# Attention numerators evicted by ScalarE instead of VectorE, and three threshold blocks loaded and summed before the main loop

## The diff under test

ScalarE takes the copy of the numerators: it stands between the two exponentials of the steps g % 8 == 1, and a semaphore of ScalarE replaces that of VectorE. The loads of the first three W1 blocks are issued with x's chunks 10, 12 and 14, and their six half-block sums stand behind the last normalisation, ahead of the copy of K's last tile and of the loop. The remaining 26 sums of W1 are spread four to three steps, over steps 0 to 18; those of W2 stand one step earlier.

```diff
-GAM_AT = {}
+GAM_AT = {-1: list(range(2 * GR))}
+for _i in range(2 * NGAM - 2 * GR):
+    GAM_AT.setdefault((3 * _i) // 4, []).append(2 * GR + _i)
 for _i in range(2 * NGAM):
-    GAM_AT.setdefault((5 * _i) // 8, []).append(_i)
-for _i in range(2 * NGAM):
-    _g = 21 + (9 * _i) // 8
+    _g = 20 + (9 * _i) // 8
...
     def sync_program(e):
+        def for_threshold(i):
+            src = (w1d if i < NGAM else w2d)[256 * (i % NGAM):256 * (i % NGAM + 1), :]
+            if i >= GR:
+                e.wait_ge(v_gam, 2 * (i - GR + 1))
+            e.dma_start(out=gam[i % GR][:], in_=src.rearrange("(b p) n -> p b n", p=128)
+                        ).then_inc(d_gam[i % GR], 16)
...
+            if tc >= KC - 2 * GR and tc % 2 == 0:
+                for_threshold((tc - KC) // 2 + GR)
...
                 if j == 0 and itp >= 1:
-                    e.wait_ge(v_n, itp)
+                    e.wait_ge(a_n, itp)
...
+        def numerators(itp):
+            e.wait_ge(p_pv, (itp + 1) * KC)
+            if itp >= 2:
+                e.wait_ge(v_s, itp - 1)
+            e.activation(out=un[itp % 2][:], in_=bank(4), func=AF.Copy).then_inc(a_n, 1)
...
             if g < NGR:
                 exps(0, g)
-                if den_at(g) is not None:
-                    ln_den(den_at(g))
+            if g >= 9 and g % 8 == 1:
+                numerators(g // 8 - 1)
+            if den_at(g) is not None:
+                ln_den(den_at(g))
+            if g < NGR:
                 exps(1, g)
...
-        def numerators(itp):
-            e.wait_ge(p_pv, (itp + 1) * KC)
-            e.tensor_copy(out=un[itp % 2][:], in_=bank(4)).then_inc(v_n, 1)
...
+        for i in GAM_AT[-1]:
+            absolute_sum(i)
         out_of_psum(("K", 0, TS - 1))
         for g in range(NGR + 2):
...
-            if g >= 9 and g % 8 == 1:
-                numerators(g // 8 - 1)
```

More of the change, by code:

```diff
@@ L143, in block_after @@
     return None
-STAGE = []
+STAGE = [("gam", i // 2) for i in GAM_AT[-1] if i % 2 == 0]
 for _g in range(NGR + 2):
@@ L291, in build_nc @@
     a_sg, a_lnv, a_rs, a_xn, a_v = sem("a_sg"), sem("a_lnv"), sem("a_rs"), sem("a_xn"), sem("a_v")
-    a_exp, a_ln, a_rc, a_u = sem("a_exp"), sem("a_ln"), sem("a_rc"), sem("a_u")
+    a_exp, a_n, a_ln, a_rc, a_u = sem("a_exp"), sem("a_n"), sem("a_ln"), sem("a_rc"), sem("a_u")
     v_c, v_sg, v_st, v_mv, v_xh = sem("v_c"), sem("v_sg"), sem("v_st"), sem("v_mv"), sem("v_xh")
-    v_u, v_n, v_s, v_t = sem("v_u"), sem("v_n"), sem("v_s"), sem("v_t")
+    v_u, v_s, v_t = sem("v_u"), sem("v_s"), sem("v_t")
     v_f, v_q = sem("v_f"), sem("v_q")
@@ L320, in sync_program @@
                 e.dma_start(out=b2r[:], in_=b2d[:]).then_inc(d_b2, 16)
+            if tc >= KC - 2 * GR and tc % 2 == 0:
+                for_threshold((tc - KC) // 2 + GR)
         for kind, i in STAGE:
             if kind == "gam":
-                src = (w1d if i < NGAM else w2d)[256 * (i % NGAM):256 * (i % NGAM + 1), :]
                 if i >= GR:
-                    e.wait_ge(v_gam, 2 * (i - GR + 1))
-                e.dma_start(out=gam[i % GR][:], in_=src.rearrange("(b p) n -> p b n", p=128)
-                            ).then_inc(d_gam[i % GR], 16)
+                    for_threshold(i)
             else:
@@ L561, in last_den @@
             if k == 0:
-                e.wait_ge(v_n, NITP)
+                e.wait_ge(a_n, NITP)
                 e.wait_ge(v_q, n + 2)
@@ L878, in attended @@
             e.wait_ge(a_rc, itp + 1)
-            e.wait_ge(v_n, itp + 1)
+            e.wait_ge(a_n, itp + 1)
             e.tensor_tensor(out=s_of[hp][:, qs * 512:(qs + 1) * 512], in0=un[itp % 2][:],
```

## The program it belongs to

```python
def _quantize(W):
    gamma = jnp.mean(jnp.abs(W))
    return jnp.clip(jnp.round(W / (gamma + EPS)), -1.0, 1.0)

xn = _layernorm(x)                                   # x: (8, 2048, 1024)
# attention: 16 heads of 64, mask pmask times the scores
q, k, v = (xn @ W.T for W in (Wq, Wk, Wv))
s = softmax((q @ k.T) * scale * pmask) @ v
# feed-forward with weights in {-1, 0, 1}
h = relu(xn @ _quantize(W1).T + b1)                  # 4096 wide
g = silu(h @ _quantize(W2).T + b2)
return x + s * g
```

## The kernel as it stood

| | before |
|---|---|
| time, median of 3 runs | 951.98 us (951.96 to 967.76) |
| profiled execution: its own time | 950.57 us |
| its span on the slowest core | 948.9 us |
| TensorE (PE) busy | 897.5 us, 95% |
| VectorE (DVE) busy | 743.5 us, 78% |
| ScalarE (ACT) busy | 657.9 us, 69% |
| exponentials (L684) | 512 of 1023 ns |
| numerators (L844, DVE) | 32, median 684 ns |
| ScalarE's copy of 128x512 from PSUM in the same stretch (L702) | 16 of 599 ns |
| x chunk of 512 KB, issue to landing | median 4.4 us |
| W1 block of 1 MB, issue to landing | median 6.5 us |

### One profiled run, no edit

How to read it: one execution, slowest core, us unless ns; L and a number is a source line. 1 busy time by engine, 2 the same in 40 slices (tenths; PEclk the granted TensorE clock), 3 DMA queues, 4 the chain that set the end, 5 groups by cost and what they waited for, 6 DMA issues and landing times.

```text
span 948.9 us, 34454 instructions; the slowest of 8 cores (943.0 to 948.9 us)
## 1 busy us (share of the span) xinstructions
PE 897.5 (95%) x13428; PEld 558.8 (59%) x13428; DVE 743.5 (78%) x1077; ACT 657.9 (69%) x777; POOL 27.4 (3%) x54
## 2 busy tenths in 40 slices
PE   2899887999899999999999999999999999999997
PEld 1447565665466666666666666666666665444443
DVE  3859889999778888877777888788777888632677
ACT  2568666887687877788888778778888875133322
POOL 0000000000000000000000000000000000100500
PEclk9999899999999999999999999999999999999999
DMA  9488795655221121111111211211101111531794
GB/s 211 149 216 264 221 295 148 224 184 183 72 58 48 46 48 47 47 37 35 48 47 36 58 47 47 47 47 46 37 25 47 47 47 47 162 128 67 198 326 165
DMA packets 30716, 100.84 MB, mean 106 GB/s; under 512 B 3680, under 2 KB 3680, under 8 KB 30304
## 3 DMA queue, kind: packets, MB, share of 16 engines
q1 hardware_dynamic: 20800, 75.56, 23.9%
q0 software_dynamic: 5152, 14.68, 7.3%
q10 hardware_dynamic: 4608, 8.39, 2.4%
HBM read 96.52 MB, written 8.39 MB: 111 GB/s over the span
## 4 chain that ended last, share of the span: by engine, by line
PE 84%; DVE 7%; issue 4%; DMA 2%; ACT 1%; DVEq 0%; SPq 0%; ACTq 0%
PE PS L375 43%; PE PS L366 15%; PE PS L506 12%; PE PS L531 11%; DVE arena L817 3%; DMA arena<-xP 2%; PE PS L551 2%; PE PS L462 1%; DVE arena L862 1%; DVE arena L757 1%; ACT arena L684 1%; PE PS L424 1%; DVE arena L769 0%; DVE arena L788 0%; PE PS L453 0%
## 5 line engine op out<-in xcount | busy, mean ns | idle before, releaser
L375 PE MATMUL PS<-arena 64*64 64x512 bf16 x8128 | 691.4, 379 | 10.2 <-DVE arena L788 2.8
L684 ACT ACTIVATE arena<-PS 128x1024 bf16<-128x1024 f32 x512 | 512.9, 1023 | 107.4 <-PE PS L506 102.5
L375 PEld LDWEIGHTS PS<-arena 64*64 64x64 bf16 x8128 | 403.5, 107 | 143.8 <-issue 21.7
L531 PE MATMUL PS<-arena 64*64 64x512 bf16 x2048 | 316.5, 379 | 12.7 <-DVE arena L844 9.5
L506 PE MATMUL PS<-arena 64*64 64x512 bf16 x2048 | 303.7, 378 | 0.2
L862 DVE TENSOR_TENSOR arena<-arena 128x1024 bf16<-128x1024 bf16 x256 | 174.6, 683 | 24.7 <-ACT arena L684 24.7
L531 PEld LDWEIGHTS PS<-arena 64*64 64x64 bf16 x2048 | 125.2, 107 | 54.1 <-issue 25.3
L506 PEld LDWEIGHTS PS<-arena 64*64 64x64 bf16 x2048 | 120.5, 106 | 53.3 <-issue 28.7
L366 PE MATMUL PS<-arena 128*128 128x512 bf16 x656 | 147.8, 379 | 0.0
L366 PEld LDWEIGHTS PS<-arena 128*128 128x128 bf16 x656 | 64.0, 98 | 77.7 <-issue 0.8
L869 DVE TENSOR_TENSOR arena<-arena 128x1024 bf16<-128x1024 bf16 x128 | 88.6, 692 | 13.4
(11 more groups left out here) (49 smaller groups left out, 375.6 us busy)
## 6 DMA issues: line engine op xcount, KB each, us to landing
arena<-w1b SPq DMA_DIRECT2D x16, 1024.0 KB, 6.5
arena<-w2b SPq DMA_DIRECT2D x16, 1024.0 KB, 5.6
arena<-w1b SPq DMA_DIRECT2D x32, 512.0 KB, 4.1
arena<-w2b SPq DMA_DIRECT2D x32, 512.0 KB, 3.3
arena<-xP SPq DMA_DIRECT2D x16, 512.0 KB, 4.4
arena<-xT POOLq DMA_DIRECT2D x32, 256.0 KB, 10.1
outT<-arena ACTq DMA_DIRECT2D x32, 256.0 KB, 4.2
arena<-wvb POOLq DMA_DIRECT2D x2, 1024.0 KB, 14.4
```

The lines of the kernel that those rows point to most:

```text
L375: mm = e.matmul(bank(BANK[u])[64 * m:64 * m + 64, :], stationary[c][rows, 64 * m:64 * m + 64], moving[c][rows, :], start=(r == 0 and c == ...
L531: mm = e.matmul(bank(4)[64 * hh:64 * hh + 64, :], vt[rows, col:col + 64], pt[g % PR][rows, 1024 * k + 512 * hh:1024 * k + 512 * hh + 512], ...
L684: e.activation(out=pt[g % PR].rearrange("p (k h c) -> p k h c", k=2, h=2)[:, :, r, :], in_=PS[:, 1024 * r:1024 * r + 1024].rearrange("p (k ...
```

## On the chip

Change in run time: +1.8%.

The changed kernel takes 969.44 us (median of 4 runs, 968.29 to 1005.1) against 951.97 us before (median of 4 runs, 951.80 to 967.76): 1.0184 times as long, 95% interval 1.0161 to 1.0207. It is slower by 17 us, where 941 us was predicted.

The account below looks back on a forecast made before the run. TensorE is nearly full from 300 us; between 80 and 300 us it has holes while VectorE is busy. So 952 - 13 (10 relief, 3 clock) + 2 (ScalarE's copies, late chunk) = 941 us, 8 times in 10 between 931 and 950 us.

Parts of the forecast that it names:

- the late chunk: First stage, x's last chunks: 3 MB loaded beside them may make a chunk come late, costing 1 us.
- ScalarE's copy: Main loop: ScalarE's 0.6 us copies mostly fit between its exponentials; 1 us charged in steps that also evict feed-forward units.
- The relief in the early loop: Early loop, 80 to 300 us: about 13 us of work leaves VectorE, of which 10 us becomes TensorE time.
- The clock's term: Early main loop: 3 us gained because holes no longer pull the granted clock down.
- The strongest other way: x's chunks wait 3 us per block, ScalarE costs 0.3 us in 32 rounds; near 955 us, no chance of its own.

## Review

### Why the prediction was wrong

**The main cause.** The three 1 MB blocks that are loaded among x's last chunks hold back the last chunk: it lands 15.0 us after its issue, where it took 3.4 us on the same core before. TensorE then stands idle for 5 to 8 us at a time (the hole) and falls to half clock (1.2 GHz), and the loop begins 11.0 us later (core 0). That alone would have been paid for by the early loop, which, with less work on VectorE, is 12.4 us shorter. What follows the hole isn't paid for: on some pairs of cores the clock, back at 1.00 (2.4 GHz) for some 5 us, goes to 0.81, between its two levels, for about 161 us (the stretch). Such a core needs 228.0 us for steps 0 to 72 against 215.3 us on one without it, and the slowest core sets the time. Of the 17 us, 4 to 5 are on every core and 12 to 13 are this stretch. With extra matmuls in the hole and nothing else altered, side by side on one chip, nine of ten runs took 955.2 to 959.5 us, while nine of ten runs of the changed kernel took 967 to 970 us.

On a core without the stretch the terms add up: 11.0 us for the late chunk and 5.4 us for ScalarE's copy, less the 12.4 us, make 4.0 us, and its span grew by 4.1 us. The prediction had 1 + 1 - 13 = -11 us, and no term for the stretch.

**The relief in the early loop was sized right in sum.** The prediction counted 10 us from the six sums and the copies that leave VectorE's list in the crowded early loop, and 3 us for a clock that holes no longer pull down. Steps 0 to 72 went from 227.7 to 215.3 us on a core without the stretch: 12.4 us. With the copy moved alone it was 5.6 us, with loads and sums moved alone 7.8 us (219.9 us). Not all of it is relief: with the loads alone moved, which takes nothing from VectorE, the same steps were 3.8 us shorter on this core, and 1.1 us on the mean of the eight. How the rest divides into the 10 and the 3 us wasn't measured.

**The late chunk was sized wrong: 1 us predicted, 11.0 us measured.** This step failed first. The prediction added 3 MB to the 179 GB/s of the 20 us in question and set that against 281 GB/s, a mean over 20 us. But the order on the queue counts, not the mean: the last chunk was issued 3 us behind a block twice its size, and beside V's weights. Nor did it see that VectorE's list puts the statistics of a chunk ahead of the normalising of the one before, so that one late chunk holds up two. With the loads alone moved step 0 ended 10.0 us later; with the loads alone put back it ended at 70.8 us (70.8 to 73.4 us on the eight cores), as in the kernel before (69.9 to 73.0 us).

**ScalarE's copy was sized wrong: 1 us predicted, 5.4 us measured.** The early loop gives it back, but steps 72 to 255 go from 499.0 to 504.4 us, and by the same amount (504.3 us) with the copy moved alone. That the 22 us taken from VectorE buy little from 300 us on was right; that the same copies cost little on ScalarE wasn't. TensorE was busy for 299.0 of the 300 us from 300 to 600 us, so a second exponential that starts 0.6 us later has no slack to hide in: 3.0 us of new waits in 16 pieces stand at the denominators' matmul behind the copy, and 0.5 us in 3 more; all 19 end 0.25 to 0.34 us after that exponential. Of the 5.4 us, 1.8 us stand in no listed wait.

**The clock's term left out the new hole.** The prediction had 3 us come back from fewer holes in the loop. In the loop that was the right way: on one core without the stretch TensorE was at half clock for 3.4 us of steps 0 to 72, where it was 13.6 us before. But the prediction didn't ask what a new hole ahead of the loop does. It costs twice: at half clock eight matmuls take 3.45 us instead of 1.89 us as work resumes, and the 0.81 behind it costs 13 us.

**The strongest other way was the right one, but short.** It had x's chunks wait 3 us for each of the three blocks, 9 us, and ScalarE cost 0.3 us a round, with 955 us. Measured were 11.0 us, most of it at the last chunk, and 0.23 us a round (5.4 us over the 23 rounds from step 72 on). The ordinary cores of the changed kernel came near 955 us (spans up to 954.3 us); the stretch at 0.81, which the profile of the kernel before doesn't have, makes the rest.

**What stays open.** What sets the stretch off isn't settled. It came without a hole ahead of the loop, too: in five of nine runs with the loads put back, on a chip where none of 22 runs of the kernel before showed it, and in 12 of 23 runs of the kernel before on another chip. In the profile with the loads put back, and in all others that show it, TensorE had come back from half clock 4.1 to 7.7 us earlier; but many cores came back from half clock without it. And chips differ: five runs of the changed kernel with VectorE's copy showed none on one chip, and seven of eight did on another. So what the change costs on a chip depends on how often the kernel before has the stretch there, too.

### What to carry to other kernels

Before a load is put "beside" another, look at what the displaced transfer holds up, in order, and at what is issued within a few us of it: a mean rate hides a 1 MB block ahead of a chunk that the next stage waits for. Moving work to an engine that has idle time on average costs what it delays there; look at the instruction right behind it, and at whether the bottleneck waits for that. Where the time is that of the slowest of several cores, read the span and clock of every core first: the hole that a late load leaves can cost more in the clock behind it than in itself.

### What the runs showed of the hardware

The granted clock has a third value here. Beside 0.50 and 1.00, pairs of cores (0 and 1, 2 and 3, ...) show 0.81, both cores of a pair at once, for 161.5 to 161.7 us in the changed kernel's profiles (159.3 us with the loads put back); then 1.00 comes back, and stays through the 560 us of the loop that follow, in which TensorE is busy for 99%. It costs 12.7 us, less than the 30 us that 0.19 of 161 us would make. A part of the difference is waiting: in the same 161.6 us TensorE of core 0, at 1.00, stood idle for 12.2 us, that of core 3 for 3.9 us. The rest is not explained.

The Trainium skill, "TensorE: Matmul & The Clock Gate", section "Seeing it yourself", tells of a peak-current limiter that takes a whole die to 13/16 of the clock when a third core starts dense matmuls, and holds it while the load lasts. The value agrees with 0.81; the rest doesn't, and the measurement decides: here it was pairs, it ended after 161 us under the load, and all eight cores ran dense matmuls at 1.00 for most of the kernel.
